# A Perceiver block on one core: performer and expert stages rewritten, splits and start reordered

### What does this kernel compute?

```python
# x: 256x256, ctx: 4096x256; every stage begins with a layernorm
kv = concat([LN(ctx), LN(LN(x))]) @ Wkv               # 16 heads of 64, rows normalised by rms
x = x + softmax(qn @ kn.T) @ v @ Wout + bout           # 1. cross-attention
q, k, v = heads(LN(x) @ W{q,k,v}.T + b)                # 2. performer: 16 heads of 16, 44 features
qp = exp(q.proj - |q|^2/2 - max per row and head) + 1e-4
kp = exp(k.proj - |k|^2/2 - max per head) + 1e-4
o  = (qp @ (kp.T @ v)) / (qp @ sum(kp))
x = x + relu((o @ Wo.T + bo) @ Wfc.T + bfc)
cw = top-2 of softmax(LN(x) @ Wg), renormalised        # 3. 8 experts and a shared one (weight 0.1)
x = x + sum_e cw[e] * (silu(LN(x) @ W1[e] + b1[e]) @ W2[e] + b2[e])
```

### Which lines change?

In the attention, the pass structure is written as a plan (with `ahead = 17` the passes follow one another). Context pairs from the sixth on are transposed into the score bank `s_ps[1][0]` instead of `o_ps[1]`, and scores of that turn's odd step wait for its reader. Low parts of weights and queries of later passes move from GpSimd to VectorE. The first loads, splits and transposes are reordered. Normalisation by the totals is done in four quarters; in the last pass the totals and the output use score banks.

```diff
@@ attention
+        ahead, plan = 17, []
+        def zt_ps(u, k):
+            return (o_ps[1] if u <= 4 else s_ps[1][0])[:, k, :]
+        def totals_ps(g):
+            return o_ps[g % 2] if g < NPASS - 1 else s_ps[1][0]
...
+                if u >= 5:
+                    pe.wait_ge(exp_done, 2 * (2 * (place[0, u] - 3) - 1) + 1)      # transpose_z
+                if b and unit_of.get(n // 2, 0) >= 5:
+                    pe.wait_ge(affine_done, unit_of[n // 2] + 1)                   # scores
...
-            keep_busy(nc, spare, ident[:], rows_of_w, 9)
+            keep_busy(nc, spare, ident[:], rows_of_w, 2)
...
+            def weights_lo(g, k):                                                  # now on nc.vector
+                nc.vector.tensor_tensor(w_quad[g % 2][:, k, 1, :], w_raw[:, k, :], ..., ALU.subtract).then_inc(w_lo, 1)
+            def normalise(g, part):
+                j, half = part // 2, slice(part % 2 * P, (part % 2 + 1) * P)
+                nc.vector.reciprocal(inverse[:, j, half], totals_ps(g)[:, j, half]).then_inc(inverse_done, 1)
+                nc.vector.tensor_tensor(heads_out[:, j, half], sums[:, j, half], inverse[:, j, half], ALU.mult).then_inc(out_kept, 1)
```

```diff
@@ performer
+            transposed(KEY, "Wk", k_done)
+            transposed(QUERY, "Wq", q_done)
+            exponents_of(KEY, k_lo, k_exponents)
+            exponents_of(QUERY, q_lo, q_exponents)
...
+            for half in range(KD):
+                for g in range(4 * half, 4 * half + 4):
+                    last = nc.tensor.matmul(ps[head_rows(g), 1 + half, 0:NQ], k_ctx[:, g]..., qp_t[:, g * NQ:(g + 1) * NQ], ...,
+                                            tile_position=(0, 32 * (g % 4)))
+                last.then_inc(sums_done, 1)
+            # the same with kv_ctx into bank 3 + half, o_done
...
-            nc.vector.tensor_scalar(feats[:, n], feats[:, n], FEAT_EPS, M ** -0.5, ALU.add, ALU.mult)
+            nc.vector.tensor_scalar_add(qp_t[:], ps[0:PAIR, 4:8]..., FEAT_EPS).then_inc(qp_kept, 1)
+            for half in range(KD):
+                nc.vector.reciprocal(inverse[:, half, :], ps[:, 1 + half, 0:NQ]).then_inc(inverse_done, 1)
+                nc.vector.tensor_tensor(o_t[:, half, :], ps[:, 3 + half, 0:NQ], inverse[:, half, :], ALU.mult).then_inc(ot_kept, 1)
+            nc.vector.tensor_tensor(ew.w1_second[:, :, 1, :], ew.w1_raw[1][:], ..., ALU.subtract).then_inc(ew.w1_lo, 1)
```

```diff
@@ experts
             up(Turn(0, 2))
+            up(Turn(1, 2))
             pe.wait_ge(share_done, 1)
...
-            up(Turn(1, 2))
+            down(Turn(0, 2))
...
-            pool.wait_ge(zp_done, 1)
-            run(pool, lo1, 1, E1, 2)
+            run(pool, lo1, 2, E1, 2)
...
-            down(Turn(E1 - 1, 2))
+            last_down(Turn(E1 - 1, 2))
...
+            for j in range(QT):
+                sp.wait_ge(row_added, j + 1)
+                sp.dma_start(rows_out[j], x_res[:, j, :]).then_inc(stored, 16)
```

More of the change, by code:

```diff
@@ L127, in rest @@
         self.w2_first = stay("w2_first", [P, FT, 2, D], F32R)
+        self.w1_second = stay("w1_second", [P, KD, 2, F], F32R)
+        self.number = stay("number", [P, E], mybir.dt.int32)
 def wkv_view(a):
@@ L600, in _ @@
                 for n in (e, e + 1):
-                    if exists(n):
+                    if m and exists(n):
                         keep_kt(n)
+                if m in unit_of:
+                    gain(unit_of[m])
                 if exists(e + 2):
@@ L615, in _ @@
                         square_q(t)
[L616 to L618 removed]
+                    if m == weights_pair(t):
+                        weights_hi(t)
         @block.vector
@@ L795, in _ @@
                 for t in range(1, NPASS):
+                    if m == query_pair(t, -1):
+                        queries_lo(t)
                     if m == query_pair(t, 0):
                         mean_square_q(t)
+                    if m == query_pair(t, 1):
+                        scale_q(t)
+                    if m == query_pair(t, 3):
+                        qt_rest(t)
+                    for k in range(KD):
+                        if m == weights_pair(t) + 1 + k:
+                            weights_lo(t, k)
                 if m == 2:
@@ L909, in row_norm, with performer @@
     return last
-def performer(nc, sem, a, x_res, ident, neg_half, fw, ew):
+def performer(nc, sem, a, x_res, ident, ones, neg_half, fw, ew):
     HH = H // KD
+    EW = HH * M
+    QUERY, KEY = 0, 1
     with ExitStack() as ctx:
@@ L974, in busy, with transposed, exponents_of @@
                 keep_busy(nc, ps[:, bank, 0:D], ident[:], w["Wq"][:, 0, :], count)
+            def transposed(n, name, done):
+                for half in range(KD):
+                    for k in range(KD):
+                        last = nc.tensor.matmul(qt_ps(n, half), w[name][:, k, half * P:(half + 1) * P],
+                                                zt[:, k, :], start=k == 0, stop=k == KD - 1)
+                    last.then_inc(done, 1)
+            def exponents_of(n, parts_done, done):
+                for j in range(QT):
+                    for half in range(KD):
+                        if j == 0:
+                            pe.wait_ge(parts_done, half + 1)
+                        b = ps[:, bank(n, j, half)]
+                        part_products(nc, b[:, 0:EW], lambda k, s: qk_t[:, n, half, s, j * P:(j + 1) * P],
+                                      lambda k, s: proj_p[:, s, :], 1)
+                        last = nc.tensor.matmul(b[:, EW:EW + HH], qk_sq[:, n, half, j * P:(j + 1) * P],
+                                                diag_bd[:], start=True, stop=True)
+                    last.then_inc(done, 1)
             pe.wait_ge(fw.w_in, 16 * len(w))
@@ L984, in _ @@
             pe.wait_ge(zt_kept, 1)
-            def transposed(n, name):
+            transposed(KEY, "Wk", k_done)
+            transposed(QUERY, "Wq", q_done)
+            pe.wait_ge(proj_split, 1)
+            pe.wait_ge(fw.blocks_done, 2)
+            exponents_of(KEY, k_lo, k_exponents)
+            pe.wait_ge(q_lo, KD)
+            exponents_of(QUERY, q_lo, q_exponents)
+            pe.wait_ge(key_top, 1)
+            for j in range(QT):
                 for half in range(KD):
                     for k in range(KD):
-                        last = nc.tensor.matmul(ps[:, 4 + 2 * n + half, 0:NQ], w[name][:, k, half * P:(half + 1) * P],
-                                                zt[:, k, :], start=k == 0, stop=k == KD - 1)
-                    last.then_inc(qk_done, 1)
@@ L1017, in _ @@
-            pe.wait_ge(less_done, 1)
-            busy(0, 6)
-            pe.wait_ge(feats_done, 1)
-            for g in range(NPAIR):
-                for j in range(QT):
-                    at = g * NQ + j * P
-                    last = nc.tensor.transpose(ps[0:PAIR, at // 512, at % 512:at % 512 + P],
-                                               feats[:, 0, j, g * PAIR:(g + 1) * PAIR], ident[:])
-            last.then_inc(qp_done, 1)
-            pe.wait_ge(less_done, 2)
-            busy(5, 5)
@@ L1029, in _ @@
-            pe.wait_ge(feats_done, 2)
-            for g in range(NPAIR):
-                for j in range(QT):
-                    last = nc.tensor.matmul(ps[0:PAIR, 4, g * 2 * VW:(g + 1) * 2 * VW], feats[:, 1, j, g * PAIR:(g + 1) * PAIR],
-                                            v_one[:, j, 2 * g:2 * g + 2, :].rearrange("p h d -> p (h d)"),
-                                            start=j == 0, stop=j == QT - 1)
-            last.then_inc(context_done, 1)
-            busy(5, 1)
-            pe.wait_ge(context_kept, 1)
@@ L1039, in _ @@
-            pe.wait_ge(qp_kept, 1)
-            for j in range(QT):
-                for g in range(NPAIR):
-                    last = nc.tensor.matmul(ps[:, 6 + j, g * 2 * VW:(g + 1) * 2 * VW], qp_t[:, g * NQ + j * P:g * NQ + (j + 1) * P],
-                                            kv_ctx[:, g, :], start=True, stop=True)
-            last.then_inc(o_ready, 1)
-            busy(5, 2)
-            pe.wait_ge(o_kept, 1)
-            for k in range(KD):
-                for j in range(QT):
-                    last = nc.tensor.transpose(ps[:, k, j * P:(j + 1) * P],
-                                               o[:, j].rearrange("p h d -> p (h d)")[:, k * P:(k + 1) * P], ident[:])
@@ L1065, in _ @@
-            last.then_inc(fc_done, 1)
-            busy(6, 3)
+                        last = nc.tensor.matmul(v_ps(j)[:, half, :], zt[:, k, j * P:(j + 1) * P], w["Wv"][:, k, half * P:(half + 1) * P],
+                                                start=k == 0, stop=k == KD - 1)
+            last.then_inc(v_done, 1)
+            pe.wait_ge(q_shifted, 1)
+            busy(5, 2)
+            for j in range(QT):
+                pe.wait_ge(q_shifted, 2)
+                pe.wait_ge(q_feats, j + 1)
+                for g in range(NPAIR):
+                    at = g * NQ + j * P
```

(175 more changed lines are left out.)

462 lines of the change are left out of this document (222 added, 240 removed).

### Where does the old version spend its time?

One profiled execution on the slowest core, in us unless ns is written; L12 is line 12 of the kernel. 1 busy time (PEld: TensorE's weight loads), 2 busy tenths in 40 slices (PEclk: granted clock), 3 DMA queues, 4 the chain that ended last, 5 costly groups with the idle time before them and its releaser, 6 DMA issues. The chain is left out here.

```text
span 698.8 us, 14535 instructions
## 1 busy us (share of the span) xinstructions
PE 669.7 (96%) x5220; PEld 537.6 (77%) x5220; DVE 501.0 (72%) x979; ACT 417.0 (60%) x879; POOL 235.1 (34%) x218
## 2 busy tenths in 40 slices
PE   8899999899999999999999999999999997999997
PEld 8677776677777777767767777777766886899997
DVE  4889988776877686686767768776775627867674
ACT  5788888566566666656666566465663303474651
POOL 3643455422223343222334222223220023355640
PEclk9999999999999999999999999999999979899999
DMA  5201530100000000000000000000003005256400
GB/s 162 62 31 33 193 113 1 46 1 1 1 17 16 2 31 1 2 1 16 2 1 1 1 1 1 16 3 1 1 1 114 7 1 178 71 189 216 166 27 15
DMA packets 26131, 30.50 MB, mean 44 GB/s; under 512 B 4169, under 2 KB 23762, under 8 KB 26066
## 3 DMA queue, kind: packets, MB, share of 16 engines
q1 hardware_dynamic: 25250, 28.86, 12.7%
q10 hardware_dynamic: 816, 0.79, 0.3%
HBM read 29.38 MB, written 0.26 MB: 42 GB/s over the span
## 5 line engine op out<-in xcount | busy, mean ns | idle before, releaser
L819 POOL TENSOR_TENSOR k_rms<-k_ss,neg_half 128x4 f32<-128x4 f32 x136 | 136.9, 1007 | 312.8 <-DVE k_ss L708 312.8
L558 ACT ACTIVATE probs<-s_ps,minus_bound 128x512 f32<-128x512 f32 x272 | 164.4, 687 | 90.7 <-PE s_ps L405 90.7
L168 PE MATMUL kv_ps<-w_quad,xn 128*128 128x512 f32 x816 | 210.2, 405 | 2.2 <-issue 2.2
L702 DVE SCALAR_TENSOR_TENSOR probs_sum<-probs,tile_mask,probs_sum 128x512 f32<-128x512 f32 x264 | 192.3, 764 | 4.9 <-ACT probs L558 4.6
L168 PEld LDWEIGHTS kv_ps<-w_quad,xn 128*128 128x128 f32 x816 | 148.0, 189 | 44.7 <-issue 6.9
L418 PE MATMUL o_ps<-probs,v 128*64 128x256 f32 x1088 | 132.6, 385 | 0.8 <-ACT probs L558 0.7
L405 PEld LDWEIGHTS s_ps<-q_parts,kt 64*128 64x128 f32 x1632 | 101.2, 185 | 36.3 <-issue 20.0
L405 PE MATMUL s_ps<-q_parts,kt 64*128 64x256 f32 x1632 | 115.1, 287 | 9.5 <-DVE kt L712 9.5
L686 DVE SCALAR_TENSOR_TENSOR kn<-k_rms,kv_ps 128x256 f32<-128x256 f32 x136 | 56.6, 416 | 67.7 <-POOL k_rms L819 66.9
L418 PEld LDWEIGHTS o_ps<-probs,v 128*64 128x64 f32 x1088 | 71.9, 136 | 41.9 <-issue 10.8
L550 ACT ACTIVATE kt<-s_ps 128x256 fp32r<-128x256 f32 x136 | 44.8, 382 | 62.4 <-PE s_ps L391 62.2
(11 more groups left out here) (190 smaller groups left out, 687.9 us busy)
## 6 DMA issues: line engine op xcount, KB each, us to landing
w_raw<-in_ffn_W SPq DMA_DIRECT2D x18, 1024.0 KB, 5.2
rows<-in_ctx SPq DMA_DIRECT2D x8, 512.0 KB, 4.2
w_raw<-in_L_xattn_Wkv SPq DMA_DIRECT2D x6, 256.0 KB, 3.3
wout<-in_L_xattn_Wout SPq DMA_DIRECT2D x4, 256.0 KB, 2.6
wq_raw<-in_L_xattn_Wq SPq DMA_DIRECT2D x3, 256.0 KB, 2.8
w_raw<-in_L_xattn_Wkv ACTq DMA_DIRECT2D x2, 256.0 KB, 5.2
wq_raw<-in_L_xattn_Wq ACTq DMA_DIRECT2D x1, 256.0 KB, 3.9
x_res<-in_x SPq DMA_DIRECT2D x1, 256.0 KB, 3.5
```

Of the source, the lines that this page charges most:

```text
L168: last = nc.tensor.matmul(out, stationary(k, s), moving(k, m), start=n == 0, stop=n == len(terms) - 1)
L558: nc.scalar.activation(probs[n % P_RING][:, :, c, :], s_ps[n % 2][c][:], ACT.Exp, bias=minus_bound[:]).then_inc(exp_done, 1)
L702: nc.vector.scalar_tensor_tensor(total, probs[n % P_RING][:, :, c, :], seen, total, ALU.mult, ALU.add).then_inc(sum_done, 1)
L819: nc.gpsimd.tensor_tensor(k_rms[n % 2][:].rearrange("p i c -> p (i c)"), k_ss[n % 2][:].rearrange("p i c -> p (i c)"), neg_half[:, 0:4], A ...
```

### How fast was the old version?

| what | value |
|---|---|
| median of 3 runs | 696.93 us (696.83 to 700.95) |
| profiled execution: its time, its span | 700.55 us, 698.8 us |
| busy: PE, DVE, ACT, POOL | 96%, 72%, 60%, 34% |
| attention, until x_res is written | 0 to 534.4 us |
| performer block | 534.7 to 579.1 us |
| experts, last product ends | 695.1 us |
| granted TensorE clock, mean | 0.985 |

### What was predicted before the run?

TensorE was taken to bound the attention passes, busy 96% of the span, with time to gain at stage ends. 2 + 2 + 9 + 8 + 0.7, about 22 us of 696.9, gave 675.0 us, range 666 to 684.

### Faster or slower?

| | before | after |
|---|---|---|
| median of 4 runs | 698.94 us (696.83 to 702.62) | 675.09 us (674.51 to 676.82) |
| profiled execution: its time, its span | 700.55, 698.8 us | 676.82, 675.1 us |
| granted TensorE clock, mean of that execution | 0.985 | 0.995 |

A forecast was written before the change was run, and what follows sets the result against it.

The forecast's parts named there:

- attention's beginning: Start of the attention: weights split and keys transposed earlier, giving perhaps 2 us.
- attention's passes: Four attention passes: TensorE bounds them and its products stay as they are; no gain was counted there.
- attention's end: After the last pass: quarters overlap all but the last output pair, totals no longer wait for a copy; about 2 us.
- performer: Block after the attention, 44.4 us, nearly one chain: some 33 us expected, 11 saved, counted as 9 for clock risk.
- experts' beginning: Start of the experts: second expert's weights split before, both first-layer products under the gate's chain; 8 us.
- store: End of the kernel: storing by halves without another block gives 0.7 us.
- hidden: Attention: VectorE's share of the weight splits was said to be hidden, with no time counted for it.
- The doubt about the clock: Performer: thinner filler work may drop the granted clock again, so 9 us were counted of 11.
- The way to slower: Attention, twelve turns: scores wait for ScalarE, 2 us lost each, clock low throughout performer; near 705 us; slower 0.02.

### Why was the prediction right?

The total was right, 675.09 against 675.0 us, but as a sum of misses that cancelled, so that the closeness is luck. The main causes of the measured 24 us, each put back alone: the old attention costs 10.7 us, mostly waits of TensorE in the passes, the old performer 9.0 us, the old order of experts and store 4.4 us.

| part | forecast | by the two traces |
|---|---|---|
| attention's beginning | 2 | 0.1 |
| attention's passes | 0 | 8.2 |
| attention's end | 2 | 0.8 |
| performer | 9 | 9.7 |
| experts' beginning | 8 | 3.7 |
| store | 0.7 | 1.0 |

- **The passes.** The step that failed was that TensorE's products there stay as they are, so nothing is to be had, and that the weight splits are "hidden". A TensorE that is busy 98% of a stretch of 499.5 us still stands idle for 11.65 us. Its largest wait there in the kernel before, from the view of its waits (us, times, longest):

```profile
PE s_ps L405 <- DVE kt L712: 9.5, 12, 2.0
```

  These are scores that waited for the low part of the transposed keys on VectorE: six times (3.7 us) behind the 1.75 us reciprocals; three times (2.9 us) behind a query operation that was put at the head of a turn and that itself waited 2 us for ScalarE; and once (2.0 us) while GpSimd's weight subtraction held a VectorE subtraction for 2.86 instead of 0.68 us; the other two are 0.3 and 0.6 us. After the change the wait is gone, and with the old attention put back it is 9.4 us again. With the long reciprocals alone put back, 2.0 us return. How the rest divides between queries and weights was not run; the places of the waits in the trace are its evidence.
- **The beginning.** The forecast of 2 us, because weights are split and keys transposed earlier, fails: the first scores start at 25.53 instead of 25.63 us. The first keys are transposed at 19.48 instead of 23.99 us, but ScalarE copies them only at 23.28 (before: 24.41), behind an operation on the context for which it stands idle 3.16 us, and TensorE has a projection and the next context transposes to do before the scores. The lower clock that this trace shows from 20.1 to 23.5 us is not the reason: in the five other traces with the new beginning, which do not have it, the scores start at 25.4 to 25.8 us.
- **The end.** The forecast was 2 us, the traces show 0.8. The last pair of output products alone is left after the last reciprocal, 0.70 us instead of 1.97, as foreseen. But the totals, which were to wait no longer for a copy, follow the last product with the values by 1.0 us in both kernels. Four short reciprocals with their multiplications and the semaphores between them take longer than two long ones: from the first reciprocal to the end of the last multiplication 4.85 us, before 4.34.
- **The performer.** The size was right: 9 us forecast, 9.7 by the traces, 9.0 by putting the old one back. Of the mechanism only a part is borne out. The forecast was a chain 11 us shorter, less 2 for a clock that might drop. The doubt about the clock went the other way: the new block runs at the full clock throughout, while the old one spends 10.2 us (6.8 us in the run with it put back) at 1.2 GHz. By the estimate from these two old blocks, one at the full clock would last about 39.6 us against the new one's 34.7, so that the shorter chain is worth about 5 us and the kept clock as much again.
- **The experts.** The forecast that expert 0's second layer starts some 8 us earlier was right: it starts 17.1 us after the block instead of 25.6, as the gate's two-element operation, which took 4.56 us beside a GpSimd subtraction, takes 0.18, and the second expert's first layer runs under the gate. The step that failed is that the chain gains as much: the block reaches the third expert only 3.7 us earlier. Between the two, TensorE waits 1.9 us before the second half of expert 0's second layer; this half takes 4.63 us, 3.4 of them at 1.2 GHz, where the first took 3.09; and the 1.1 us of bias products, which used to stand in front of this layer, now come behind it. The wait is for a VectorE subtraction that took 5.50 us and ended 1.1 us after GpSimd's own of 4.88; alone it takes 1.23. This collision is not new. Lines of the kernel before, first GpSimd's at the gate, then both of the same subtraction:

```profile
585.27 4.60 POOL L1271 TENSOR_TENSOR e_w_second<-w_raw,e_w_second 128x2048 fp32r<-128x2048 f32 x1 [3.84 <-DVE e_zp L1441]
...
598.54 4.81 POOL L1271 TENSOR_TENSOR w_first<-w_raw,w_first 128x2048 fp32r<-128x2048 f32 x1 [8.53 <-ACT w_first L1357]
...
598.94 5.49 DVE L1419 TENSOR_TENSOR e_act_p<-e_act_f,e_act_p 128x1024 fp32r<-128x1024 f32 x1
```

  The change took away the first and left the second, which had cost TensorE nothing: until 603.55 us TensorE was busy with the second expert's first layer and started expert 0's second layer at 604.61, just after the subtraction's end. With that first layer moved under the gate, the collision came onto the chain. The Trainium skill says of this, in "SBUF — State Buffer", section "Who interferes with whom", that a VectorE instruction with two SBUF inputs contends with a GpSimd one that reads SBUF; this trace agrees for the activations' subtraction, 5.50 against 1.23 us. Holding GpSimd back freed that subtraction (1.22 us), but moved the collision to the next expert and gained 0.6 us in all, no more than the runs scatter.
- **The way to slower.** Scores waiting for ScalarE in each of twelve turns, because context tiles are transposed into a score bank, did not come about: the waits of TensorE in the passes have no such row, and the performer kept the full clock.

Part of the gain depends on the clock. The runs of the kernel before took from 695.1 us, at a mean granted clock of 0.995, to 702.8 us, at 0.983; the profiled run after had 0.995 and took 676.82 us. At the same mean clock the difference is thus about 18 us; the rest, some 6 us by this estimate, which rests on single executions, is that the new kernel loses the full clock less often.

### What carries over to other kernels?

On an engine that is 98% busy, list what its idle time waits for before calling a stage closed: twelve waits for one VectorE operation, 9.5 us in all, were worth about as much here as the rewriting of a whole stage. Split long operations of a helper engine that stand in front of what the bound engine needs, and put what itself waits at the end of a turn. And where two engines block each other, moving one of them away from a wait only helps if it meets no other: here the stall at the gate went away, the one on the first expert, hidden before behind another product, came onto the chain, and holding GpSimd back moved that one to the second expert.

### What did the runs show of the hardware that had not been expected?

- After GpSimd's reduction across partitions, the next ordinary operation on GpSimd started some 7 us late, in every case that was run: 7.46 us idle before the iota (a tiny operation that writes the numbers 0 to 7) in the kernel after, 6.87 us before a subtraction in the kernel before, and with the iota moved to the next block, 19 us later, still 7 us after that block began. A tiny operation right behind the reduction takes the pause out of the way, worth 5.4 us here. The Trainium skill, "GPSIMD Engine Reference", section "2.1 Instruction dispatch", gives about 6 us for the first call of freshly loaded code; the runs show a pause of that order on the way back to ordinary operations.
- In the new performer, sixteen recorded matmuls with 32 stationary columns (88 rows), at four column positions, took 1.07 us in all, while sixteen with 64 stationary columns (128 rows) and as many moving columns, 256, took 1.95 us in the attention.
